# Own-edge layer 1 as two 64-row matmuls into two banks, and one far tile in three turned with its halves exchanged

### What is the reference?

```python
h = relu(layernorm(x))                                  # 50000 x 64
e = concatenate([h[row], h[col]], axis=-1)              # edges x 128
e = softplus(e @ W0 + b0)                               # W0 128 x 128, layer 1
e = softplus(e @ W1 + b1)                               # W1 128 x 128, layer 2
e = e @ W2 + b2                                         # W2 128 x 64, layer 3
x = x + segment_sum(e, row)
# then h = relu(layernorm(x)) and a second network with its own layers
```

### What was edited?

Layer 1 of both own units becomes one step: two matmuls with 64 rows each, `w0_own` no longer padded, the first into `ps_1`, the second into `ps_in`, read from a copy `own_cols` of the block's columns that a DMA loads. In each far unit one of the three tiles is turned with its halves exchanged (gathered rows to partitions 0 to 63), the matmuls of the two halves are issued in turn, and layer 1 of that tile uses `w0_swapped`, W0 with its halves exchanged. The order on TensorE changes in the slots of own unit 1 and far unit 0. Layer 3's node order of own units follows, and a small tile (`log_var`) is dropped.

```diff
-                for h in range(2):
-                    half = slice(h * D, (h + 1) * D)
-                    V.tensor_tensor(w0_own[half, h * HID:(h + 1) * HID], w0_parts[0][half, :], w0_parts[1][half, :],
-                                    ALU.add)
+                V.tensor_tensor(w0_own[:, :], w0_parts[0][:, :], w0_parts[1][:, :], ALU.add)
...
+        SWAPPED = (2, 2, 0)
...
+                        def load_cols(b, q, turn):
+                            wait_from(sp, pre1_done, NU * (b - 1) + UNITS.index(("own", 1)) + 1, passed_sp)
+                            sp.dma_start(own_cols[:, :], h0_cols[:, bass.ds(b * TW, TW)]).then_inc(cols_loaded, 16)
...
+                                wait_from(pe, exp1_done, NU * b + UNITS.index(("own", 1)) + 1)
+                                halves = ([], [])
                                 for j in range(GT):
-                                    cols = slice(j * P, (j + 1) * P)
-                                    M(ps_in[D:128, cols], gathered[q * GK + k][:, j * D:(j + 1) * D],
-                                      ident[:, :], start=True, stop=True)
-                                    lo, hi = windows[k * GT + j]
-                                    for sub in range(lo, hi):
-                                        w = sub - (k * GT + j - 1)
-                                        at = (k * 2 + w) * FW + j * P
-                                        last = M(ps_in[0:D, cols], own_rows[q][:, sub * D:(sub + 1) * D],
-                                                 dst_hot[q][:, at:at + P], start=(sub == lo), stop=(sub == hi - 1))
+                                    c, swapped = k * GT + j, j == SWAPPED[k]
+                                    lo, hi = windows[c]
+                                    halves[1 - swapped].append((j, None))
+                                    halves[swapped].extend((j, sub) for sub in range(lo, hi))
+                                for pair in itertools.zip_longest(*halves):
+                                    for h, item in enumerate(pair):
+                                        if item is None:
+                                            continue
+                                        j, sub = item
+                                        to = ps_in[h * D:(h + 1) * D, j * P:(j + 1) * P]
+                                        if sub is None:
+                                            last = M(to, gathered[q * GK + k][:, j * D:(j + 1) * D], ident[:, :],
+                                                     start=True, stop=True)
+                                        else:
+                                            lo, hi = windows[k * GT + j]
+                                            at = (k * 2 + sub - (k * GT + j - 1)) * FW + j * P
+                                            last = M(to, own_rows[q][:, sub * D:(sub + 1) * D],
+                                                     dst_hot[q][:, at:at + P], start=(sub == lo), stop=(sub == hi - 1))
...
+                        def layer1_own(b, q, turn):
+                            wait_from(pe, exp1_done, NU * b)
+                            wait_from(pe, in_ready, GK * b)
+                            pe.wait_ge(cols_loaded, 16 * (b + 1))
+                            for k, to in enumerate((ps_1, ps_in)):
+                                half = slice(k * D, (k + 1) * D)
+                                M(to[:, 0:TW], w0_own[half, :], own_cols[half, :],
+                                  start=True, stop=True).then_inc(pre1_done, 1)
 
                         def layer1(i):
...
-                                if is_far(i):
-                                    last = M(ps_1[:, 0:FW], w0_s[:, :], in_t[(GK * q + k) % 2][:, :], start=True, stop=True)
-                                else:
-                                    w = HALF // 2 * P
-                                    for h in range(2):
-                                        last = M(ps_1[:, h * w:(h + 1) * w], w0_own[:, h * HID:(h + 1) * HID],
-                                                 h0_cols[:, bass.ds(b * TW + k * w, w)], start=True, stop=True)
+                                s, at_in = SWAPPED[k], in_t[(GK * q + k) % 2]
+                                for a, z, w in ((0, s, w0_s), (s, s + 1, w0_swapped), (s + 1, GT, w0_s)):
+                                    if a < z:
+                                        last = M(ps_1[:, a * P:z * P], w[:, :], at_in[:, a * P:z * P], start=True, stop=True)
...
                         def order(i, unit):
-                            out = [(0, layer1(i)), (1, layer2(unit(1)))]
-                            if is_far(unit(-1)):
+                            out = [(1, layer2(unit(1)))]
+                            if i == 0:
+                                out.insert(0, (0, layer1_own))
+                            elif i == 2:
+                                out.append((0, layer1(i)))
+                            elif is_far(i):
+                                out.insert(0, (0, layer1(i)))
+                            if is_far(unit(-1)) and i != 1:
                                 out.append((-1, turn_rows(unit(-1))))
                             out.append((2, layer3(unit(2))))
                             if is_far(unit(3)):
                                 out.append((3, merge(UNITS[unit(3)][1])))
+                            if i == 1:
+                                out.append((-1, turn_rows(unit(-1))))
                             return out
...
-                            out = [(0, exp(i, ps_1, b0_s, pre1_done, pre2_done, h1, exp1_done)),
+                            out = [(0, exp(i, ps_in if UNITS[i] == ("own", 1) else ps_1, b0_s, pre1_done, pre2_done, h1, exp1_done)),
```

More of the change, by code:

```diff
@@ L2 @@
 import concourse.mybir as mybir
+import itertools
 from contextlib import ExitStack
@@ L133, in gnn_program @@
         w0_s = sb("w0_s", [128, HID])
-        w0_own = sb("w0_own", [128, 2 * HID])
+        w0_own = sb("w0_own", [128, HID])
+        w0_swapped = sb("w0_swapped", [128, HID])
         w1_s = sb("w1_s", [HID, HID])
@@ L165, in gnn_program @@
         s_cz, s_ci, s_w, s_pm = sem("const_zeroed"), sem("const_made"), sem("weights_loaded"), sem("pair_mean_made")
-        s_gz, s_own = sem("diagonal_zeroed"), sem("own_weights_made")
+        s_gz = sem("diagonal_zeroed")
         s_wd = sem("diagonal_loaded")
@@ L208, in _ @@
                 V.memset(gw2_s[:, :], 0.0).then_inc(s_gz, 1)
-                V.memset(w0_own[:, :], 0.0).then_inc(s_own, 1)
                 dve.wait_ge(s_ci, 1)
@@ L217, in _ @@
                 V.tensor_scalar(half_mean[D:128, :], pair_mean[D:128, :], w_high, None, ALU.mult)
-                dve.wait_ge(s_w, 16 * 18)
-                dve.wait_ge(s_own, 1)
-                for h in range(2):
-                    half = slice(h * D, (h + 1) * D)
-                    V.tensor_tensor(w0_own[half, h * HID:(h + 1) * HID], w0_parts[0][half, :], w0_parts[1][half, :],
-                                    ALU.add)
+                dve.wait_ge(s_w, 16 * 20)
+                V.tensor_tensor(w0_own[:, :], w0_parts[0][:, :], w0_parts[1][:, :], ALU.add)
                 V.tensor_scalar(w0_up[:, :], w0_s[:, :], 0.0, None, ALU.max).then_inc(s_up, 1)
@@ L266, in _ @@
                 col = lambda v: v.rearrange("(p a) -> p a", a=1)
-                loads = [(w0_s[:, :], w0), (w1_s[:, :], w1), (w2_s[:, :], w2),
+                loads = [(w0_swapped[D:128, :], w0[0:D, :]), (w0_swapped[0:D, :], w0[D:128, :]), (w0_s[:, :], w0), (w1_s[:, :], w1), (w2_s[:, :], w2),
                          (b0_s[:, :], col(b0)), (b1_s[:, :], col(b1)),
@@ L273, in _ @@
                     loads += [(w0_parts[k][h:h + D, :], w0[k * D:(k + 1) * D, :]) for k in range(2)]
-                assert len(loads) == 18
+                assert len(loads) == 20
                 for to, fr in loads:
@@ L702, in edges0 @@
                 hot = t("hot", [128, GT * HW], 2 * GK)
+                own_cols = t("own_cols", [128, TW], 1)[0]
                 own_rows, x_rows = (t(n, [128, BW], 2) for n in ("own_rows", "x_rows"))
@@ L709, in edges0 @@
                 h1_rows = t("h1_rows", [128, SUBS * MW], 2)
-                mean, var, log_var, rstd = (t(n, [128, SUBS], 2) for n in ("mean", "var", "log_var", "rstd"))
+                mean, var, rstd = (t(n, [128, SUBS], 2) for n in ("mean", "var", "rstd"))
                 rows_loaded, x_loaded, h1_stored, x1_stored, local_loaded = (
@@ L713, in edges0 @@
                                                                 "local_loaded"))
+                cols_loaded = s("cols_loaded")
                 dst_hot_ready, x_ready = s("dst_hot_ready"), s("x_ready")
@@ L785, in store_x1 @@
                                          groups(total[q][:, :], D)).then_inc(x1_stored[q], 16)
-                        rounds(sp, [(0, load_rows), (0, load_local), (LAG + 2, store_h1), (LAG + 2, store_x1), (1, load_x)], BLOCKS, 2)
```

(24 more changed lines are left out.)

### What did one profiled run look like?

How to read it: one execution, slowest core, us unless ns; L and a number is a source line. 1 busy time by engine, 2 the same in 40 slices (tenths; PEclk the granted TensorE clock), 3 DMA queues, 4 the chain that set the end, 5 groups by cost and what they waited for, 6 DMA issues and landing times. The chain is left out here.

```text
span 2059.1 us, 37167 instructions
## 1 busy us (share of the span) xinstructions
PE 1484.0 (72%) x10067; PEld 1099.1 (53%) x10067; DVE 1071.9 (52%) x3261; ACT 975.9 (47%) x2261; POOL 1098.6 (53%) x1151
## 2 busy tenths in 40 slices
PE   0033337999999999999999999346555556555656
PEld 0022225777777777777777777224333334433434
DVE  4899992555455555555555555236334433444344
ACT  0277884666666766666666666012111111111144
POOL 0499974444444444544444442676666666666600
PEclk9999999999999999999999999667777777777765
DMA  1355543443434434434434433322222222222159
GB/s 31 76 116 122 127 99 80 104 108 88 115 97 98 116 92 102 116 82 113 109 87 115 106 89 82 69 47 65 53 48 51 53 53 52 47 53 52 35 165 335
DMA packets 428697, 187.85 MB, mean 91 GB/s; under 512 B 381769, under 2 KB 407766, under 8 KB 428650
## 3 DMA queue, kind: packets, MB, share of 16 engines
q1 hardware_dynamic: 336168, 129.09, 24.4%
q0 software_dynamic: 28224, 32.57, 8.2%
q10 hardware_dynamic: 64258, 25.65, 4.3%
HBM read 131.42 MB, written 55.79 MB: 91 GB/s over the span
## 5 line engine op out<-in xcount | busy, mean ns | idle before, releaser
L805 POOL DMA_INDIRECT fast_gathered<-h_table,fast_gather_i x441 | 437.3, 992 | 524.3 <-PE bank L941 367.4
L1141 POOL DMA_INDIRECT fast_gathered<-h_neighbours_table,fast_index_i x441 | 423.9, 961 | 198.4 <-issue 178.3
L1041 ACT ACTIVATE fast_h<-bank,b_s 128x384 f32<-128x384 f32 (+1 forms) x490 | 302.0, 623 | 244.1 <-PE bank L953 169.3
L1202 PE MATMUL node_sums<-twice,fast_self_rows 128*64 128x128 f32 x784 | 135.9, 414 | 265.1 <-DMA fast_gathered<-h_neighbours_table,fast_index_i 261.5
L1202 PEld LDWEIGHTS node_sums<-twice,fast_self_rows 128*64 128x64 f32 x784 | 117.0, 216 | 305.0 <-issue 305.0
L1233 ACT ACTIVATE fast_z_in<-node_sums 128x512 f32<-128x512 f32 x49 | 29.3, 597 | 525.2 <-PE node_sums L1208 287.5
L1048 ACT ACTIVATE fast_h<-fast_h 128x384 f32<-128x384 f32 (+1 forms) x490 | 263.0, 557 | 0.0
L837 DVE TENSOR_TENSOR fast_message<-bank,b_s 128x192 f32<-128x192 f32 x147 | 52.5, 357 | 354.7 <-PE bank L988 296.8
L1187 DVE BATCH_NORM_STATS2 z_stats<-z_t (+1 forms) x48 | 33.3, 694 | 370.9 <-ACT z_t L1244 302.6
L967 PE MATMUL bank<-fast_h,w_s 128*128 128x384 f32 (+1 forms) x490 | 221.8, 534 | 0.5 <-ACT fast_h L1048 0.5
L1208 PE MATMUL node_sums<-fast_hot,fast_gathered 128*64 128x256 f32 (+1 forms) x980 | 207.8, 418 | 19.2 <-issue 19.2
(11 more groups left out here) (232 smaller groups left out, 2671.6 us busy)
## 6 DMA issues: line engine op xcount, KB each, us to landing
fast_local<-local_rows SPq DMA_DIRECT2D x49, 576.0 KB
h_neighbours_table<-fast_h_rows SPq DMA_DIRECT2D x49, 320.0 KB
fast_self_rows<-h_neighbours_table SPq DMA_DIRECT2D x49, 320.0 KB
h_table<-prep_normed ACTq DMA_DIRECT2D x49, 256.0 KB, 2.8
fast_own_rows<-h_table SPq DMA_DIRECT2D x49, 256.0 KB
x_plus_h<-fast_total SPq DMA_DIRECT2D x49, 256.0 KB
finish_resid<-x_plus_h SPq DMA_DIRECT2D x49, 256.0 KB
prep_xin<-in_x SPq DMA_DIRECT2D x48, 256.0 KB
```

Source lines behind the costliest of these rows:

```text
L805: pool.indirect_dma_start(gathered[slot][:, j * D:(j + 1) * D], None, h0_t, bass.IndirectOffsetOnAxis(ap=gather_i[q][:, n:n + 1], axis=0))\
L1041: A(to[at][:, 0:w], psum[:, 0:w], ACT.Exp, bias=b_s[:, :]).then_inc(done, 1)
L1141: pool.indirect_dma_start(gathered[q][:, c * MW:(c + 1) * MW], None, h1_t, bass.IndirectOffsetOnAxis(ap=index_i[q][:, c:c + 1], axis=0))\
L1202: nc.tensor.matmul(banks[6 + q % 2][h * D:(h + 1) * D, k * P:(k + 1) * P], self_rows[q][:, at:at + D], twice[:, :], start=(k == 0), stop=F ...
```

### What were the times without the change?

| | |
|---|---|
| time, median of 3 runs | 2078.18 us (2077.76 to 2082.0) |
| the profiled execution's own time | 2061.28 us |
| its span | 2059.1 us |
| mean granted TensorE clock over the span | 0.894 of full speed |
| busy over the span: PE, DVE, ACT, POOL | 72%, 52%, 47%, 53% |

### What happened to the run time?

Faster: a run takes 2.4% less time than it did.

The changed kernel takes 2030.58 us (median of 4 runs, 2027.77 to 2031.09) against 2080.09 us (2077.76 to 2084.19): ratio 0.9763, 95% interval 0.975 to 0.9776, 49.5 us less. Its profiled execution took 2030.64 us, span 2028.7 us.

A forecast was written before the change was run, and what follows sets the result against it. TensorE was taken to bound the first message stage: 0.87 + 0.65 - 0.2 - 0.45 = 0.87 us a block, times 49 about 43 us, so 2078 becomes 2035. Predicted 2033 us, range 2002 to 2068.

The forecast's parts named there:

- The two 64-row matmuls run beside each other: Own units' layer 1: matmuls on different row halves and banks overlap, 1.82 us a block becoming about 0.95, saving 0.87 us.
- matmuls that run one after the other: Own units' layer 1: if the two row halves do not overlap, some 2070 us remains for the kernel.
- Levelling the halves of the turning: Far units' turnings: exchanging one tile's halves leaves the longer half 13 matmuls a block instead of 16, saving about 0.65 us.
- Cutting the far layer 1 in two: Three far layer-1 matmuls are each cut in two with other weights; extra starts cost an estimated 0.2 us a block.
- The first own unit's layer 2 losing its cover: The second unit's layer 1 no longer runs ahead of this layer 2, so TensorE waits 0.15 us a block.
- The late copy: First far turning moves behind the merge; its 0.49 us copy has one layer-2 matmul to hide under, exposing 0.3 us.

### Why the forecast time held, and which of its steps did not

The forecast was 2033 us, in a range of 2002 to 2068; the changed kernel took 2030.58 us against 2080.09. The main cause is the expected one: TensorE bounds the first message stage, and the change takes 0.72 us of each of its 49 blocks (19.39 us became 18.67), 35 us in all. Timed again beside a kernel before of 2061.45 us, the change gave 36.1 us. So some 35 of the 49.5 us are this mechanism, and the sum of the forecast, 43 us, was too large for it by 8: 0.11 us a block in the own step and 0.04 in the costs.

- **The two 64-row matmuls run beside each other.** This was the step on which the most hung, and no row of before showed it. Both take 1.06 us together; with both on the same row half, and nothing else changed, the step took 1.91 us and the kernel 2073.25 us, 42.7 us more. The Trainium skill's page "TensorE: Matmul & The Clock Gate" (Part 3, The mechanism) says that matmuls on different row groups of the array overlap; this trace agrees (1.06 us against 1.91). The forecast put the rest of the step at 0.95 us, so it took the saving for 0.87 us a block where it was 0.76: this term was mis-sized. For matmuls that run one after the other it named some 2070 us, but its own terms leave nothing there (0.65 - 0.2 - 0.45), which is 2078.
- **Levelling the halves of the turning** was forecast at 0.65 us a block, and the three turnings did become 0.65 us shorter (3.94 us became 3.29; three matmuls fewer, of two passes at the forecast's 0.12 us, would have been 0.72). But only some 0.4 us of that shorten the block. Behind the third turning, layer 1 starts as late after the turning's start as before (2.35 us, 2.31 before), because the copy that it needs begins no sooner (1.73 us after that start, 1.69 before). Why the copy does not come sooner stays open.
- **Cutting the far layer 1 in two** was put at 0.2 us a block and cost 0.08.
- **The first own unit's layer 2 losing its cover** was put at 0.15 us; from the merge ahead of it to its own start the distance grew by 0.13 us, from 1.13 to 1.26.
- **The late copy** is the step that failed. The forecast had the first far unit's copy exposed for 0.3 us, since its turning moves behind the merge; that copy began 0.21 us after its turning, not 0.6, and its layer 1 waits for nothing (it starts 0.96 us after the layer 2 ahead of it, which took 0.95 before). Instead the third far unit's copy is waited for: layer 3 to layer 1 there grew from 1.07 to 1.32 us. That wait comes with the exchanged tile and not with the new order: it was 1.28 us with the exchange and the old own step, 1.09 us with the new own step and no exchange. With 0.2 us of smaller delays elsewhere (the merge ahead of the first turning, layers 2 and 3), costs and waits came to 0.69 us a block, where 0.65 were forecast, in other places.

The nearness of 2033 to 2030.58 is thus partly luck. The other 14 us of the measured 49.5 go with where the kernel before ran: it took 2080 us in the first comparison and on one chip, and 2061 to 2063 us on two others, while the changed kernel took 2030.58 and, on one of those two, 2025.35. What the executions near 2080 us have more of was not caught in a profile. What points to pauses: with the exchanged tile alone, on a chip where the kernel before took 2079.51 us, the kernel took 2086.52 us, and between 400 and 1240 us ScalarE stood still 28 times for 0.7 to 4.2 us with nothing that the profile shows to wait for; elsewhere, with the kernel before at 2061.45 us, the same kernel took 2049.98 us with 7 such pauses. The first profile of the whole change has 4, its second none. Against the chip alone as the reason speaks that the own part alone, on the chip of the 28 pauses, has none there. That the kernel before has them in its executions near 2080 us is argued, not shown.

In TensorE's blocks the parts do add up. By the median of all blocks, the own part alone takes 0.27 us out of a block (19.38 us became 19.11), the exchanged tile alone 0.41 (18.97), and both together 0.69 (18.69). So the own part, whose step by itself saves 0.76 us, brings less than the exchange, since two thirds of that go into longer times elsewhere in the block. In the kernel's time they do not add up. The own part alone gave 32.6 us where the kernel before took 2079.51; the exchanged tile adds 16 us to it (2046.87 to 2030.58, timed apart), but alone it gave between a loss of 7.0 and a gain of 11.5 us, with ScalarE's pauses in both runs. With a wait added that starts the block's local rows later, as the column copy does in the full change, it gave 27.5 us without pauses; the wait alone gave 3.4 us. This suggests that part of what the own step brings is the later start of the loads. These runs were on different chips, so it is not shown, and how the loads bring about the pauses stays open.

### What carries over to other kernels?

Where a matmul has only 64 rows, try two of them on different row halves: here two of 512 float32 columns, in different banks, took 1.06 us together, against 1.91 in the same banks on one half. Where two column halves run side by side, the longer one counts (three turnings went from 3.94 to 3.29 us when they were levelled), so exchange work between them until they are even. Then look whether what follows can start sooner: behind one of the three turnings it could not, and 0.2 us came back as a wait. When two parts of a change are timed apart and do not add up, compare their undisturbed blocks first, measure each beside the kernel before on the same chip, and look at what one of them does to the loads.

### What did the runs show of the hardware?

In the kernel with the exchanged tile alone ScalarE paused once for 4.23 us with no releaser on this core, in a stretch where the DMA share was 1.10. VectorE stood still beside it, for 5.41 us. Two profiles of that kernel, on two chips, had 28 and 7 such pauses of ScalarE. VectorE pauses in this way in other kernels too, between 400 and 1240 us 4 times in the first profile of the kernel before and 20 times in the first one of the whole change (2.5 to 5.4 us), whose median block is 18.69 us all the same. After TensorE had stood still for 3.12 us in such a pause, its granted clock over the next 3.1 us was 0.51, the lower of its two levels (1.2 GHz), against 1.00 in the busy stretch ahead of it: the four instructions of own layer 1 then took 1.87 us to the next start instead of 0.91, and the layer 2 behind them 1.25 instead of 0.64. So this pause cost TensorE 3.12 us and then 1.57 us more.
